# Residual additions on VectorE, and a shorter lag in the second attention

**Profiler page.** One profiled execution on the slowest core, in us unless ns is written; L12 is line 12 of the kernel. 1 busy time (PEld: TensorE's weight loads), 2 busy tenths in 40 slices (PEclk: granted clock), 3 DMA queues, 4 the chain that ended last, 5 costly groups with the idle time before them and its releaser, 6 DMA issues. The chain is left out here.

```text
span 1415.5 us, 37499 instructions
## 1 busy us (share of the span) xinstructions
PE 1238.0 (87%) x10370; PEld 1146.5 (81%) x10418; DVE 1221.2 (86%) x4839; ACT 975.5 (69%) x3172; POOL 824.4 (58%) x864
## 2 busy tenths in 40 slices
PE   4888888825999999986999999999983699999997
PEld 3777777725999999985888788887882699999997
DVE  2799999957999999975899889999975599999997
ACT  3887778603666666655988888888960366666665
POOL 0156666676555555554548767877766355555554
PEclk9999999856999999997999899999975799999999
DMA  6911111111222222219200000000001122222221
GB/s 186 189 33 32 33 36 34 38 45 37 73 68 67 73 67 72 65 37 252 63 1 25 25 17 25 25 23 23 23 26 37 50 65 66 73 68 70 72 71 34
DMA packets 114407, 82.03 MB, mean 58 GB/s; under 512 B 23239, under 2 KB 105691, under 8 KB 114208
## 3 DMA queue, kind: packets, MB, share of 16 engines
q1 hardware_dynamic: 96096, 45.38, 13.2%
q0 software_dynamic: 18112, 34.27, 7.3%
HBM read 43.44 MB, written 39.66 MB: 59 GB/s over the span
## 5 line engine op out<-in xcount | busy, mean ns | idle before, releaser
L879 ACT ACTIVATE hh<-bank,wst 128x128 f32<-128x128 f32 x1240 | 353.7, 368 | 185.6 <-PE bank L706 185.6
L706 PE MATMUL bank<-xsT,wst 128*128 128x128 f32 x2480 | 331.6, 278 | 0.0
L718 PE MATMUL bank<-experts,hh 128*128 x2480 | 329.5, 276 | 1.1 <-ACT hh L879 1.1
L461 POOL DMA_INDIRECT rows_by_pair<-X,idx_rows x256 | 251.1, 981 | 98.3 <-issue 70.6
L706 PEld LDWEIGHTS bank<-xsT,wst 128*128 128x128 f32 x2480 | 305.4, 194 | 0.0
L718 PEld LDWEIGHTS bank<-experts,hh 128*128 128x128 f32 x2480 | 303.7, 193 | 1.4 <-issue 1.4
L483 POOL DMA_INDIRECT out_dram<-yo,xs x155 | 160.8, 1037 | 146.2 <-issue 80.7
L483 POOL DMA_INDIRECT between_blocks<-yo,xs x155 | 162.2, 1046 | 137.4 <-DVE yo L1301 73.3
L780 ACT ACTIVATE ps<-es,negm 128x128 f32<-128x128 f32 x512 | 164.0, 407 | 0.0
L1281 DVE COPY wst<-experts 128x258 f32 x620 | 155.5, 293 | 0.6
L1278 DVE TENSOR_SCALAR xsn<-xs 128x128 f32<-128x128 f32 x310 | 111.2, 359 | 49.6 <-DMA xs<-rows_by_pair 31.2
(11 more groups left out here) (150 smaller groups left out, 2410.1 us busy)
## 6 DMA issues: line engine op xcount, KB each, us to landing
xs<-rows_by_pair SPq DMA_DIRECT2D x310, 66.5 KB
X<-in_x_dram SPq DMA_DIRECT2D x32, 256.0 KB, 4.0
X<-between_blocks SPq DMA_DIRECT2D x32, 256.0 KB, 4.0
experts<-in_L_ffn_W_dram SPq DMA_DIRECT2D x32, 128.0 KB, 2.6
rows_by_pair<-X,idx_rows POOLq DMA_INDIRECT x256, 2.3
between_blocks<-yo,xs POOLq DMA_INDIRECT x155
out_dram<-yo,xs POOLq DMA_INDIRECT x155
rows_by_pair<-no_row SPq DMA_DIRECT2D x1, 1862.0 KB, 15.3
```

What stands on the lines that cost most here:

```text
L461: pool.indirect_dma_start(rows_dram, bass.IndirectOffsetOnAxis(ap=idx_rows[l][:, n:n + 1], axis=0), X[:, n, :], None).then_inc(scattered, 16)
L706: mm = pe.matmul(HH_[k][:, c * P:(c + 1) * P], wst[k][:, c // 2, (c % 2) * P:(c % 2 + 1) * P], xsT[k % 2][:, :], start=True, stop=True)
L718: mm = pe.matmul(y, hh[k % 2][:, 2 * e + c, :], w2_c.rearrange("p a d -> p (a d)"), start=(c == 0), stop=(c == 1))
L879: ins = act.activation(hh[k % 2][:, c, :], HH_[k][:, c * P:(c + 1) * P], func, bias=wst[k][:, c // 2, HID + c % 2:HID + c % 2 + 1])
```

**Timings so far.**

| what | us |
|---|---|
| median of three runs | 1412.7 |
| the runs | 1414.82, 1405.93, 1412.7 |
| the profiled execution's own time | 1417.33 |
| its span in the trace | 1415.5 |

**Task.**

```python
x = x + _L0_gnn_ref(_layernorm(x), adj, W, a)            # 1 head, elu(softmax(mask(leaky(s1 + s2))) @ h)
x = x + _L0_ffn_ref(_layernorm(x), Wg, ..., W1, b1, W2, b2)  # top 2 of 8 experts, relu
x = x + _L1_gnn_ref(_layernorm(x), adj, W, a)            # 4 heads of 32
x = x + _L1_ffn_ref(_layernorm(x), gate_w, ..., W2, b2)      # top 2 of 8 experts, gelu
```

**Change tried.** GpSimd's add_elu goes, and VectorE gets `residual` in its place: in the first attention it also takes off the 1 that mn has too much, so that the expert biases b2 of the first block lose 1 in place of 2; in the second it is a plain addition. In the second attention ScalarE's exp_less moves from unit 2 to unit 1 and VectorE's elu from unit 3 to unit 2; the addition follows in unit 3, and everything behind it (transposes2, logits, take_logits, first, second, ranks, weights, place, exp_logits, the scatter) has a lag smaller by one step. In the first attention VectorE's place 0 and 1 stand somewhat later in the step.

```diff
-            def add_elu(l, q):
-
-                rows = X[:, QG * q:QG * q + QG, 0:P]
-                pool.wait_ge(elu_done, l * NQ + q + 1)
-                pool.tensor_tensor(rows, rows, mn[q % 2][:, :].rearrange("p (g d) -> p g d", g=QG),
-                                   ALU.add).then_inc(resid_done, 1)
...
-                for t in range(-1, NQ + 8 + 2 * l):
-                    q = t - 4 - 2 * l
-                    if 0 <= q < NQ:
-                        add_elu(l, q)
+                for t in range(-1, NQ + 8 + l):
...
-                    b, part = divmod(t - 8 - 2 * l, BQ)
+                    b, part = divmod(t - 8 - l, BQ)
...
-                    if there(t, 6 + l, NQ):
-                        pe.wait_ge(x2T_copied, l * NQ + t - 5 - l)
+                    if there(t, 6, NQ):
+                        pe.wait_ge(x2T_copied, l * NQ + t - 5)
...
                 def transposes2(t):
-                    if not there(t, 5 + 2 * l, NQ):
+                    if not there(t, 5 + l, NQ):
...
                 def logits(t):
-                    if not there(t, 5 + 2 * l, NQ):
+                    if not there(t, 5 + l, NQ):
...
                             elif u == 1:
                                 copy_xT(t, j)
-                            elif u == 2:
                                 exp_less(*late[0:2])
-                            else:
+                            elif u == 3:
...
                     dve.wait_ge(ex_done, l * NQ + t - 3)
-                    wait(dve, resid_done, l * NQ + t - 5)
                     dve.scalar_tensor_tensor(mn[k][:, :], ex[k][:, :], 1.0, hp[k][:, :], ALU.min,
                                              ALU.max).then_inc(elu_done, 1)
 
+                def residual(t, j):
+
+                    if not there(t, 4, NQ):
+                        return
+                    rows, more = xcols(t - 4, 0, P), mn[j % 2][:, :].rearrange("p (g d) -> p g d", g=QG)
+                    dve.wait_ge(elu_done, l * NQ + t - 3)
+                    if l:
+                        ins = dve.tensor_tensor(rows, rows, more, ALU.add)
+                    else:
+                        ins = dve.scalar_tensor_tensor(rows, more, -1.0, rows, ALU.add, ALU.add)
+                    ins.then_inc(resid_done, 1)
...
                 def take_logits(t):
-                    if not there(t, 6 + 2 * l, NQ):
+                    if not there(t, 6 + l, NQ):
...
                 def first(t, n):
 
-                    b, exists = batch(t, 7 + 2 * l)
+                    b, exists = batch(t, 7 + l)
...
                         negated_leaky_max(t, j, 0)
-                        place(t, 0)
                         row_stats(t, 1)
                         first(t, 1)
-                        place(t, 1)
+                        place(t, 0)
                         row_stats(t, 0)
                         first(t, 2)
+                        place(t, 1)
...
                         second(t, 1)
+                        residual(t, j)
                         weights(t, 3)
...
                                 second(t, 1)
                                 weights(t, 3)
+                                residual(*late[0:2])
                             maxima(t, j, u)
...
                                 weigh_half(t - 4, 0)
+                                elu(*late[0:2])
                                 first(t, 7)
...
                                 second(t, 2)
-                                elu(*late[0:2])
                                 second(t, 3)
...
-                    V.tensor_scalar(b2_all[:, :, :], b2_all[:, :, :], -2.0, None, ALU.add).then_inc(b2_less, 1)
+                    V.tensor_scalar(b2_all[:, :, :], b2_all[:, :, :], -1.0, None, ALU.add).then_inc(b2_less, 1)
```

More of the change, by code:

```diff
@@ L609, in transposes2 @@
                 def transposes2(t):
-                    if not there(t, 5 + 2 * l, NQ):
+                    if not there(t, 5 + l, NQ):
                         return
-                    q = t - 5 - 2 * l
+                    q = t - 5 - l
                     if l:
@@ L621, in logits @@
                 def logits(t):
-                    if not there(t, 5 + 2 * l, NQ):
+                    if not there(t, 5 + l, NQ):
                         return
-                    q = t - 5 - 2 * l
+                    q = t - 5 - l
                     wait(pe, lg_done, l * NQ + q)
-                    placed = l * NR + min(max((t - 8 - 2 * l) // BQ + 1, 0), NR)
+                    placed = l * NR + min(max((t - 8 - l) // BQ + 1, 0), NR)
                     wait(pe, placing, (placed - 1) * PLACE_LINKS + 2)
@@ L634, in ranks @@
                 def ranks(t):
-                    b, exists = batch(t, 8 + 2 * l)
+                    b, exists = batch(t, 8 + l)
                     if not exists:
@@ L640, in ranks @@
                     pe.wait_ge(second_chosen, (l * NR + b) * SECOND_LINKS + 5)
-                    pe.wait_ge(lg_done, l * NQ + min(t - 5 - 2 * l, NQ))
+                    pe.wait_ge(lg_done, l * NQ + min(t - 5 - l, NQ))
                     pe.matmul(G_[:, 0:width], lower[:, :], pc[:, :], start=True, stop=False)
@@ L678, in _ @@
                     pe.wait_ge(consts_pool, 12)
-                attention_steps(pe, step, 7 + 2 * l)
+                attention_steps(pe, step, 7 + l)
                 pe.wait_ge(tvals_done, l + 1)
@@ L819, in copy_x2T @@
                 def copy_x2T(t):
-                    if there(t, 5 + 2 * l, NQ):
-                        q = t - 5 - 2 * l
+                    if there(t, 5 + l, NQ):
+                        q = t - 5 - l
                         act.wait_ge(x2T_done, l * NQ + q + 1)
@@ L862, in _ @@
                 inverse_deviation(-1)
-                attention_steps(act, step, 7 + 2 * l)
+                attention_steps(act, step, 7 + l)
                 if l:
@@ L1022, in elu @@
                     dve.wait_ge(ex_done, l * NQ + t - 3)
-                    wait(dve, resid_done, l * NQ + t - 5)
                     dve.scalar_tensor_tensor(mn[k][:, :], ex[k][:, :], 1.0, hp[k][:, :], ALU.min,
                                              ALU.max).then_inc(elu_done, 1)
+                def residual(t, j):
[8 more added lines that the diff above has]
+                    ins.then_inc(resid_done, 1)
                 def take_logits(t):
-                    if not there(t, 6 + 2 * l, NQ):
+                    if not there(t, 6 + l, NQ):
                         return
-                    q = t - 6 - 2 * l
+                    q = t - 6 - l
                     dve.wait_ge(logits_done, l * NQ + q + 1)
@@ L1237, in _ @@
                     add_eps(-1)
-                attention_steps(dve, step, 7 + 2 * l)
+                attention_steps(dve, step, 7 + l)
                 link = linker(plan, l * PLAN_LINKS, PLAN_LINKS)
```

**Predicted.** The prediction took VectorE to bound both attentions. From 1412.7 us it took 11 us (first attention), added 5 (second attention's steps) and took 4 (drain), with expert stages unchanged: about 1402 us, range 1388 to 1416.

**After the run.** The kernel now needs 1.4% more time.

The changed kernel took 1430.2 us (1429.67 to 1431.72, four runs) against 1411.5 us for the kernel before (1405.93 to 1414.82, four runs): 1.0138 times as long, 95% interval 1.0104 to 1.0173. The prediction was 1402 us.

What follows compares the result with a forecast made beforehand.

Steps and rivals of the forecast that it cites:

- VectorE is the bound in both attentions: Steady part of both attentions: VectorE busy nine tenths or more of almost every slice, so its time per step decides.
- the 0.1 to 0.35 us forecast: Second attention: growth per step, the new operation's 0.68 us against stretched products and waits removed; about 5 us in all.
- forecast net cost of 1 us: Second attention: about 5 us lost in longer steps, about 4 us won back in the drain.
- shorter drain: End of second attention: one step less of lag moves one batch's chain of small operations under other work, about 4 us.
- The forecast saving of 11 us: First attention: what was counted of the 15 us, because ScalarE's own loop, with gaps, comes close behind.
- the 15 that its sum gave: First attention: 9 us over 32 steps from the addition's move, some 6 us from the wait for TensorE's ranks.
- The strongest way to slower: Second attention: ELU and addition both wait behind GpSimd's row scaling, some 0.7 us a step, ending near 1431 us.

**Why the prediction was wrong.**

The main cause: in the second attention the change puts the ELU and the residual addition on VectorE between the row maxima of unit 2 and those of unit 3. VectorE works in order, so the maxima of unit 3, for which ScalarE and through it TensorE wait, came 6.42 us behind those of unit 2 in the step read, before 4.07 us; from 700 to 1040 us ScalarE's wait for maxima rose from 36.9 to 70.3 us. With the two operations put back behind these maxima, and nothing else changed, the kernel took 1375.6 us in place of 1430.2 us: the places alone cost 55 us. Some of this goes with TensorE's clock: from 700 to 1020 us the mean granted clock (1.00 is the 2.4 GHz level) was 0.96 in the changed kernel and 0.99 with the operations put back, and no run takes this part out. Before and after the change it was the same (0.96 from 700 to 1040 us), so the clock is not what made the changed kernel slower than the one before.

What the 55 us are made of. The ELU stands in its new place before its exponential is there: VectorE waits 23.8 us for it in 24 steps, ScalarE having the exponential last in its unit 1, behind a copy. With the exponential moved ahead of the softmax exponentials and two copies on ScalarE, and VectorE's list untouched, the wait is gone and the kernel takes 1401.3 us: 29 us. With the addition also behind the maxima it takes 1383.4 us: 18 us more, for work that VectorE has to do in either place. The last 8 to 9 us are the ELU's place; there it overlaps with GpSimd's row scaling and takes 972 ns in place of 681. Why it costs this, the stretch or the place ahead of the maxima, no run separates. These parts were measured in this order; in another order they may divide otherwise. The kernel before itself took 1411.5, 1407.6 and 1409.4 us in the three sets of runs, so differences across sets are sure to some 4 us; by the ratios to it the three parts are 27, 19 and 9 us.

Point by point:

- VectorE is the bound in both attentions, so the sum goes by its time per step. This is the step that failed, in the second attention. Already before, VectorE was at nine tenths in only seven of that stretch's twelve slices, and not in almost every one. VectorE's working time per step did stay about as it was: the step less the waits was 12.1 us before ((340 - 16.7) / 26.75) and 12.2 us after ((340 - 47.1) / 24), near the low end of the 0.1 to 0.35 us forecast. But the step grew by 1.46 us, 1.34 of them waits, from 0.62 to 1.96 us a step. The prediction counted what the operations cost and did not ask, at their new places, whether their inputs would be there and who waits for what stands behind them. So a forecast net cost of 1 us (5 us for the steps, less 4 us for a shorter drain) became 41 us: with the first attention's change alone the kernel took 1389.4 us in place of 1430.2 us.
- The first attention: right in its mechanism, too small in size. The forecast saving of 11 us held back 4 of the 15 that its sum gave, because ScalarE's loop is close; 18.9 us were saved up to the first tile table (307.1 to 288.2 us), and with this part alone the kernel took 1389.4 us where the kernel before took 1407.6 us, 18 us less. Where the some 4 us beyond the 15 come from stays open; the addition's move and the placing's later start were not tried apart. The products fell from 1176 and 1179 ns to 224 and 171 ns, the addition takes 688 ns, and VectorE's wait for TensorE's ranks fell from 5.7 to 0.6 us. The Trainium skill (SBUF — State Buffer, "SBUF: two separate sides") says that a VectorE operation with two SBUF inputs and a GpSimd operation that reads SBUF exclude each other for a whole instruction; the trace of before agrees: a product that started 0.08 us after GpSimd's addition lasted 1.17 us beside the addition's 1.18 us.
- The shorter drain: 4 us forecast; from the last maxima of the second attention to its tile table it took 35.2 us after (1068.1 to 1103.3) and 42.8 us before (1047.0 to 1089.8), 7.6 us less.
- The strongest way to slower that was named, near 1431 us, gave nearly the measured time by another cause, so its closeness is luck: both operations waiting behind GpSimd's row scaling for 0.7 us a step. In the changed kernel the addition took 683 ns, not stretched, and the ELU 772 in place of 682 ns. That collision is seen only at the ELU, and it goes with the smallest of the three parts.

Against the kernel with the first attention's change alone (1389.4 us), the addition on VectorE with the shorter lag is a gain once its place is right: with both operations behind the maxima, and the exponential in ScalarE's unit 2 as before, the kernel took 1374.4 us. The drain gives some 9 us of these 15; how much the addition itself gives was not tried apart from the lag.

The Trainium skill (Perfetto Trace Analysis, "Optimization Strategy") has one look for the gaps on the engine that is to be made faster, and for the semaphore that ends them. Here two gaps, at the ELU for its exponential and at the softmax's scores (es) for ScalarE's rectification (rel), hold 38.4 of VectorE's 47.1 us, and closing the first was worth 29 of the 55 us.

**What to carry to other kernels.**

When an operation moves in an in-order list, its duration is only one of three terms; the other two are when its input will be ready at the new place, and which operation behind it others wait for. Both can be read from the timeline. Keep what feeds other engines (here the maxima of the next unit) ahead of work whose result is wanted a step later; on the same engine, with the same load, this order was worth 55 us of 1430. Where, as here, no engine is full any more, the engines wait for each other in a ring; the longest wait in it, VectorE's 23.8 us for the exponential, was a good place to start, but it was only half of the loss.

**What the runs showed of the hardware.**

A VectorE operation of 64 elements per partition or fewer can cost as much as the GpSimd operation that it meets: 1176 ns on average beside GpSimd's addition of 1178 ns, and some 210 ns without. Moving such a GpSimd operation moves the cost to whichever VectorE operation it then meets: with the exponential and the ELU sooner in the second attention and the addition left on GpSimd, the operation that had taken 963 ns (l<-oh) took 210 ns, and the one on four elements that makes negm went from 212 to 403 ns on average, four times a step.

Not every GpSimd operation does this. Before the change a two-input VectorE product ran at its usual 0.21 us in the middle of a GpSimd power of 8 elements that is shown as 1.68 us long:

```profile
885.25 1.68 POOL L414 TENSOR_TENSOR X<-X,neghalf 128x8 f32<-128x8 f32 x1
...
885.76 0.21 DVE L1077 TENSOR_TENSOR eq<-eq,cst 128x64 f32<-128x64 f32 x1
```

The Trainium skill (SBUF — State Buffer, "SBUF: two separate sides") has whichever of the two starts first hold the shared ports for the whole instruction; for this one the measurement says otherwise, or its span in the trace is longer than its hold on the port. These runs do not tell which.
